# Regrouping attention's eight PSUM banks: three in turn for the row maxima, one for the weighed values

### What does this kernel compute?

```python
# layer 0, attention
att1 = softmax(where(causal, q1 @ k1.T * scale, -inf))
att2 = softmax(where(causal, q2 @ k2.T * scale, -inf))
y = (att1 - lam * att2) @ v            # then normalised per head
s = y @ c_w
# layer 1, attention: window of 128 keys, clipped keys score 0 and have no value
s = (softmax(window_scores) @ v_window) @ wo.T + bo
# both layers
x = x + s * silu(ffn(xn))              # ffn: 8 experts, top 2
```

### Which lines change?

The eight banks are dealt out anew. In layer 0: one bank for general products, three in turn for maxima scores, three in turn for exponential scores, one for weighed values. In layer 1: two, three, two, one. The waits follow the number of banks: with three in turn TensorE waits for the bank used three halves earlier; with one general bank it waits until the product before has been read; with one bank of weighed values it waits until the group before has been copied.

```diff
+    RING = 3
+    T_RING, GENERAL = (3, 1) if layer == 0 else (2, 2)
...
-        G = [R.ps[:, i, :] for i in range(2)]
-        s_bank, t_bank = ([R.ps[:, 2 * u + i, :] for i in range(2)] for u in (1, 2))
-        Y = [R.ps[:, 6 + i, :].rearrange("p (f s) -> p f s", f=2) for i in range(2)]
+        G = [R.ps[:, i, :] for i in range(GENERAL)]
+        s_ring = [R.ps[:, GENERAL + i, :] for i in range(RING)]
+        t_ring = [R.ps[:, GENERAL + RING + i, :] for i in range(T_RING)]
+        Y = R.ps[:, 7, :].rearrange("p (f s) -> p f s", f=2)
+        assert BANKS % RING == 0 and BANKS % T_RING == 0 and GENERAL + RING + T_RING == 7
+
+        def s_bank(n, i):
+            return s_ring[(2 * n + i) % RING]
+
+        def t_bank(n, i):
+            return t_ring[(2 * n + i) % T_RING]
...
-            return G[use(step if isinstance(step, int) else FIRST_FULL, name) % 2]
+            return G[use(step if isinstance(step, int) else FIRST_FULL, name) % GENERAL]
...
-                lone_wait(pe, g_free, use(step, name) - 1)
+                lone_wait(pe, g_free, use(step, name) + 1 - GENERAL)
...
-                    lone_wait(pe, s_free, b * BANKS + (2 * m + i - 1))
+                    lone_wait(pe, s_free, b * BANKS + (2 * m + i + 1 - RING))
...
-                    lone_wait(pe, t_free, step * BANKS + (2 * n + i - 1))
+                    lone_wait(pe, t_free, step * BANKS + (2 * n + i + 1 - T_RING))
...
-                    lone_wait(pe, y_free, b * GROUPS + (g - 1))
+                    lone_wait(pe, y_free, b * GROUPS + g)
```

More of the change, by code:

```diff
@@ L1140, in scores_for_max @@
                     fine, mask = two_blocks, R.mask_late_q[:]
-                ins = score_matmul(j, s_bank[i], i, per, SHIFT_ROW, fine, mask,
+                ins = score_matmul(j, s_bank(n, i), i, per, SHIFT_ROW, fine, mask,
                                    lambda m: q[:, h0 + m, late * P:(late + 1) * P], lambda m: k[:, h0 + m, 0:w])
@@ L1166, in scores @@
                     left, right = (lambda m: k[:, h0 + m, P:SEQ]), (lambda m: q[:, h0 + m, P:SEQ])
-                ins = score_matmul(j, t_bank[i], 1 - i, per, HALF, fine, mask, left, right)
+                ins = score_matmul(j, t_bank(n, i), 1 - i, per, HALF, fine, mask, left, right)
                 if j == per + 1:
@@ L1203, in weigh @@
                         i, m = 1 - j // 2, j % 2
-                        strip = Y[g % 2][j * VW:(j + 1) * VW, part, :]
+                        strip = Y[j * VW:(j + 1) * VW, part, :]
                         if not late:
@@ L1312, in exp @@
                     act.wait_ge(t_full, b * BANKS + (2 * n + i + 1))
-                    nc.scalar.activation(probs[:, (n // 3) % 2, n % 3, i * 512:(i + 1) * 512], t_bank[i], ACT.Exp, scale=SCALE).then_inc(t_free, 1)
+                    nc.scalar.activation(probs[:, (n // 3) % 2, n % 3, i * 512:(i + 1) * 512], t_bank(n, i), ACT.Exp, scale=SCALE).then_inc(t_free, 1)
             def copy_weighed(b, g):
                 act.wait_ge(weighed, b * (2 * GROUPS) + 2 * (g + 1))
-                nc.scalar.copy(weighed_t[:, g // 2, g % 2, :, :], Y[g % 2]).then_inc(y_free, 1)
+                nc.scalar.copy(weighed_t[:, g // 2, g % 2, :, :], Y).then_inc(y_free, 1)
             def log_stat(b):
@@ L1423, in search @@
                     by_half = maxima[:, late, :].rearrange("p (h a) -> p h a", a=A)
-                    nc.vector.tensor_reduce(by_half[:, h0:h0 + heads, a], s_bank[i].rearrange("p (m k) -> p m k", k=P * (late + 1)),
+                    nc.vector.tensor_reduce(by_half[:, h0:h0 + heads, a], s_bank(n, i).rearrange("p (m k) -> p m k", k=P * (late + 1)),
                                             AX.X, ALU.max).then_inc(s_free, 1)
```

### What does the profiler show before the change?

How to read it: one execution, slowest core, us unless ns; L and a number is a source line. 1 busy time by engine, 2 the same in 40 slices (tenths; PEclk the granted TensorE clock), 3 DMA queues, 4 the chain that set the end, 5 groups by cost and what they waited for, 6 DMA issues and landing times. The chain is left out here.

```text
span 1353.5 us, 38128 instructions
## 1 busy us (share of the span) xinstructions
PE 1071.2 (79%) x12376; PEld 808.5 (60%) x12376; DVE 809.8 (60%) x1668; ACT 799.8 (59%) x1892; POOL 615.5 (45%) x918
## 2 busy tenths in 40 slices
PE   4359998588999798899987344999857888978885
PEld 3349998355565455556554244999824655655553
DVE  4676664568777577777751357666436664755641
ACT  4845555057777677777776342655514665656663
POOL 6256553023455456555665416655303242444443
PEclk9999999579999899999998555999958898989997
DMA  6402222322332222232200340222212122222210
GB/s 181 113 24 69 70 69 47 93 56 58 85 77 58 58 57 65 67 85 68 57 20 9 94 109 16 71 69 68 55 47 63 44 64 66 55 62 64 52 48 20
DMA packets 144615, 86.43 MB, mean 64 GB/s; under 512 B 16547, under 2 KB 138037, under 8 KB 144469
## 3 DMA queue, kind: packets, MB, share of 16 engines
q1 hardware_dynamic: 135828, 66.72, 18.9%
q0 software_dynamic: 8640, 17.71, 5.6%
HBM read 30.06 MB, written 15.60 MB: 34 GB/s over the span
## 5 line engine op out<-in xcount | busy, mean ns | idle before, releaser
L1424 DVE TENSOR_REDUCE at_maxima<-ps 128x2 f32<-128x512 f32 (+1 forms) x576 | 371.7, 683 | 226.3 <-PE ps L1117 223.9
L1313 ACT ACTIVATE at_probs<-ps 128x512 f32<-128x512 f32 x576 | 320.8, 598 | 108.8 <-PE ps L1117 104.2
L1116 PE MATMUL ps<-tables 64*128 64x256 bf16 (+1 forms) x2304 | 229.6, 260 | 128.9 <-DMA stack<-at_pieces 62.3
L1117 PE MATMUL ps<-stack 62*128 62x256 bf16 (+3 forms) x3072 | 265.6, 255 | 2.4 <-issue 2.4
L717 ACT ACTIVATE ex_hid<-ps,ex_w 128x128 f32<-128x128 f32 x568 | 162.0, 368 | 120.3 <-PE ps L690 111.2
L1116 PEld LDWEIGHTS ps<-tables 64*128 64x128 bf16 x2304 | 91.7, 96 | 229.7 <-issue 193.9
L646 POOL DMA_INDIRECT ex_rows<-xn_rows,ex_ids_now x142 | 143.7, 1012 | 110.4 <-PE ps L681 68.7
L1117 PEld LDWEIGHTS ps<-stack 62*128 62x128 bf16 (+1 forms) x3072 | 167.1, 99 | 13.7 <-issue 2.6
L750 DVE COPY ex_w<-weights 128x1156 f32 x142 | 109.3, 769 | 103.8 <-issue 102.8
L1005 POOL DMA_INDIRECT at_chosen_y<-list_out,at_slot x128 | 130.1, 1017 | 55.3 <-issue 29.0
L690 PE MATMUL ps<-ex_rowsT,ex_w 128*128 128x128 f32 x1136 | 154.8, 281 | 0.0
(11 more groups left out here) (188 smaller groups left out, 1504.2 us busy)
## 6 DMA issues: line engine op xcount, KB each, us to landing
stack<-at_pieces SPq DMA_DIRECT2D x192, 128.0 KB, 2.7
stack<-at_pieces SPq DMA_DIRECT2D x192, 64.0 KB
list_out<-ex_result SPq DMA_DIRECT2D x142, 64.0 KB, 1.5
weights<-in_L_w SPq DMA_DIRECT2D x4, 1024.0 KB, 5.6
weights<-in_L_w SPq DMA_DIRECT2D x16, 256.0 KB, 6.6
xn_rows<-xn SPq DMA_DIRECT2D x8, 512.0 KB, 3.3
ex_rows<-xn_rows,ex_ids_now POOLq DMA_INDIRECT x142, 2.6
x<-in_L_attn_x SPq DMA_DIRECT2D x4, 512.0 KB, 6.1
```

What stands on the lines that cost most here:

```text
L1116: return nc.tensor.matmul(fine(bank, j), R.eye[tile, j, :], mask[tile], start=(j == 0), stop=True, skip_group_check=(j > 0))
L1117: return nc.tensor.matmul(bank[:, j - 2, :], left(j - 2)[tile], right(j - 2)[tile], start=False, stop=True, skip_group_check=True)
L1313: nc.scalar.activation(probs[:, (n // 3) % 2, n % 3, i * 512:(i + 1) * 512], t_bank[i], ACT.Exp, scale=SCALE).then_inc(t_free, 1)
L1424: nc.vector.tensor_reduce(by_half[:, h0:h0 + heads, a], s_bank[i].rearrange("p (m k) -> p m k", k=P * (late + 1)), AX.X, ALU.max).then_inc ...
```

### What were the times without the change?

| | |
|---|---|
| time, median of 3 | 1352.54 us (1351.52 to 1356.94) |
| span of the profiled execution | 1353.5 us |
| mean granted TensorE clock | 0.898 |
| TensorE matmul busy | 1071.2 us (79%) |
| VectorE busy | 809.8 us (60%) |
| ScalarE busy | 799.8 us (59%) |
| GpSimd busy | 615.5 us (45%) |

### What was expected?

TensorE was taken to set layer 0's pace, and the split, 12 stack DMAs and their landing layer 1's. Terms: 15 (maxima) + 10 (exponentials) + 1 (layer 1) - 7 (general bank) = 19 us less, 1334 us, range 1319 to 1346.

### What happened to the run time?

New time over old: 0.9876, so faster.

| | before | after |
|---|---|---|
| time, median of 5 each | 1355.13 us (1351.52 to 1356.94) | 1338.99 us (1333.39 to 1340.81) |
| ratio of the times | | 0.9876, 95% interval 0.9851 to 0.9902 |
| span of the profiled execution | 1353.5 us | 1331.6 us |
| mean granted TensorE clock | 0.898 | 0.894 |

The change makes the kernel 16.1 us faster, median against median. The profiled execution of after was the quickest of its five, so its span shows 21.9 us less.

A forecast was written before the change was run, and what follows sets the result against it.

The forecast's parts named there:

- the main mechanism: Layer 0's attention: TensorE waits for score banks still read by VectorE's maxima (19.5 us in 400) or ScalarE's exponentials (10.5 us).
- The third maxima bank: Layer 0: a third bank takes away two thirds of VectorE's share of TensorE's waits, 15 of 23 us.
- The third exponentials bank: Layer 0: a third bank takes away nearly all of ScalarE's share of TensorE's waits, 10 of 12 us.
- The single general bank: Layer 0: one or two products in each of 16 steps wait 0.2 to 0.4 us, costing 5 to 8 us.
- Layer 1, forecast at 1 us: Layer 1's attention: saved waits for maxima mostly become longer waits for the stack; 1 us saved.
- The bank of weighed values: A single bank costs nothing: its copy precedes, on ScalarE, the exponentials that TensorE waits for anyway.
- case for the other side: Layer 0: TensorE behind ScalarE at ten general-bank uses a step outweighs the gain, about 1360 us; slower by over 0.5%: 0.06.

### Why was the prediction right, and where its terms were off?

**Main cause.** The third bank for maxima makes the whole gain. Layer 0's attention works in steps of 12 slots, each of two halves; in a half TensorE writes one bank of scores that VectorE reduces to maxima and one that ScalarE exponentiates. VectorE is busy only 60% of the span, but its work in a step is lumpy: between the reductions it subtracts and casts the q/k pieces (1.21, 0.67 and 1.20 us) and divides. In such a burst TensorE ran into the bank that VectorE had not read. A third bank for maxima lets TensorE go half a slot further, and VectorE catches up later in the step. With three maxima banks alone (two for exponentials, two general, one for weighed values) the kernel ran at 0.9867 of the time before (0.9835 to 0.9899), as fast within the noise as the full change at 0.9876 (0.9851 to 0.9902). Layer 0's stage, the stretch between the first and the last copy of projected q and k, went from 413.5 us with pairs to 395.1 us with three.

**The forecast.** 19 us less were forecast, 1334 us from 1352.5; 16.1 us less were measured, ratio 0.9876 (0.9851 to 0.9902). The direction and the main mechanism, VectorE's maxima as the larger wait, were right. That the sum came within 3 us is in part luck: the maxima bank brought 3.4 us more than forecast and the general bank cost 3.0 less, against 8.3 us too much for the exponentials and 1 for layer 1. The sum had four terms (a step, the work on one sequence, takes about 28 us; stages are read from one profiled execution each, and 1 or 2 us between them are not clear of noise):

- *The third maxima bank, forecast at 15 us, two thirds of VectorE's share of the waits.* Measured 18.4 us of stage, the term of the sum that was too small. The forecast took 0.85 us as a typical wait; the 29 waits for maxima before make 19.5 us, 0.67 each. The median step fell by 1.03 us (28.31 to 27.28), in more than one burst: 0.62 us in the stretch behind the split's first subtraction, 0.31, 0.25 and 0.36 us in the three stretches from the second attention's turned values to the first q/k projection, while the stretch between these bursts grew by 0.51 us, where VectorE catches up. Each saving is less than one reduction (0.68 us), as a buffer of one more half slot would give.
- *The third exponentials bank, forecast at 10 us, nearly all of ScalarE's waits.* This step failed. Adding it to a kernel with three maxima banks and one general bank left the median step at 27.55 us and the stage 1.7 us shorter (399.1 to 397.4); the times were 1341.96 and 1338.99 us, and the intervals of their ratios overlap (0.9879 to 0.9927 and 0.9851 to 0.9902). Adding it with the one general bank to pairs of maxima banks left the ratio at 1.0013. Of the 10.5 us that the profile of before puts down to ScalarE, 13 waits of 0.44 us, 5.7 us in all, were real: each ended 0.14 us after an exponential. They did vanish, and the stretch behind the shift transposes fell by 0.30 us. But the next slot's scores need maxima banks that VectorE still holds, so TensorE arrived earlier and waited longer, and that stretch rose by 0.30 us. The forecast added up two readers' waits as if each could be recovered by itself; both sit in the same burst, and only the later of the two releases counts.
- *The single general bank, forecast to cost 7 us.* Measured 4.0 us of stage (395.1 to 399.1), 0.0036 in the ratio. One place was named correctly: the shift transposes, which now wait 0.26 us for the cast of the product before. That delay fell into a wait that came right after it anyway and cost nothing in the full steps. What stays there is 0.14 us a step at the first q/k projection, behind the copy of v, which ScalarE starts only after three activations for the silu: in one step the copy ended at 431.12 us and the projection started at 431.43, with two general banks at 427.92 and 428.08. The larger part, 2.3 us, lies ahead of the first shift transposes, where the pipeline fills (40.7 us against 38.4); there the granted clock differed too (0.50 against 1.00 in 238 to 242 us), and how much of it is the bank's stays open.
- *Layer 1, forecast at 1 us.* With the third maxima bank in layer 1 alone, and one bank of weighed values in both layers, the ratio was 1.0014 (0.9993 to 1.0035). TensorE's waits for maxima fell there from 11.2 to 4.1 us, those for the 12 DMAs of the stack and their landing rose from 50.3 to 60.2 us, and the step stayed at 19.8 us (19.7 before).

The bank of weighed values was forecast to be free, and it is: 413.8 us of stage with two, 413.5 with one. By the code its copy stands ahead, on ScalarE, of the exponentials that TensorE must wait for in any case. Together, in the order weighed values, maxima, general, exponentials: -0.3 - 18.4 + 4.0 - 1.7 = -16.4 us, the whole difference of the stage (413.8 to 397.4).

The forecast's case for the other side, that one general bank would put TensorE behind ScalarE at ten products a step and end at 1360 us, did not come about: in the profile after only two of the ten are held up by ScalarE's copy, the shift transposes (3.4 us in 400) and the first q/k projection.

**A label that misled.** The profile after says that TensorE waited 20.2 us for exponentials in layer 0, twice as much as before. By the code the second half of a slot, with three banks in turn, needs the exponentials of three halves earlier, and they had ended long before. Take one stop of 0.74 us, after which TensorE started at 582.14 us: the exponentials of the bank that it needed had ended at 580.15. The exponential that the label names ended at 582.07, 0.07 us before the start, and right behind it ScalarE itself sat idle for 0.63 us waiting for TensorE. The reduction of the maxima bank that TensorE needed ran from 581.17 us for 0.67 us, and ended 0.30 us before the start. So it is throughout: the 13 waits that the profile puts down to VectorE started 0.30 or 0.39 us after a reduction's end, and so did, at 0.30 to 0.39 us, 22 of the 24 put down to ScalarE, whose exponentials had ended only 0.01 to 0.18 us before. With VectorE's subtraction cut from 1.21 to 0.40 us and ScalarE's work as it was, the 0.74 us were gone and the step 0.80 us shorter. With a fourth maxima bank and only two for exponentials, the waits with that label were 2.2 us. The Trainium skill's Perfetto Trace Analysis, section "DVE / Act Engine Instruction (TENSOR_ADD, Activation, etc)", puts the reported end before the time at which the semaphore update has spread to all engines, so that a release cannot be seen at once; the gap of 0.30 us after the reduction agrees with that. The 0.07 us are short even beside ScalarE's own releases: 0.14 us for the real waits before.

### What carries over to other kernels?

Before giving a buffer pair a third member, ask which reader has bursts, not which is busiest: the extra bank pays where the reader falls behind for a while and catches up within the step. Don't add up the waits for two readers of the same pipeline: take the one that releases last, and test each ring alone, since here the second ring, with the general bank that it took, brought nothing measurable on top of the first. When a wait seems to move to another engine, look whether that engine was itself idle right after, waiting for the one it is said to hold up; if it was, doubt the label, and look which engine's work ended the same time before each of the starts.

### What did the runs show that was not expected?

- A fourth bank for maxima, with two for exponentials and one general, was still worth something: 0.9833, against 0.9903 with three and the same others. A step fell by another 0.52 us, and GpSimd's rows became the longest wait in layer 0 (14.7 us in 380).
- The labelled waits are a poor measure of the gain. In 290:690 those for the two score readers were 30.0 us before (19.5 + 10.5) and 24.8 after (20.2 + 4.6), with new ones of 8.2 us beside them (4.1 + 3.4 + 0.7), while a step got 0.76 us shorter at the median. The stretches between TensorE's general products, step by step, showed what each bank did.
